# Flamingo block with d = 256: the second attention's steps rebuilt, its norm taken into them

## The chip, the cores and the metric

One core of one Trainium2 chip runs the whole program. The metric is device time in microseconds. The kernel before takes 2113.84 us (median of 3 runs, 2113.75 to 2116.28).

## The reference

`x` is 8 batches x 512 tokens x 256, and a context of the same shape is given. Four sublayers follow one another, each on a layer norm of `x`, each added to `x` times the tanh of a gate:

```
x = x + tanh(g_xattn[0]) * mlstm(layernorm(x), ctx)          # 4 heads
x = x + tanh(g_ffn[0])   * bitnet(layernorm(x))              # 256 -> 1024 -> 256
x = x + tanh(g_xattn[1]) * attention(layernorm(x), ctx)      # the part that changes
x = x + tanh(g_ffn[1])   * experts(layernorm(x))             # 8 experts, top 2
```

The attention has 16 heads of 64, all in fp32:

```
qp = einsum('btm,em->bte', q, Wq);  kvp = einsum('btm,em->bte', kv, Wkv)
scores = einsum('bhid,bhjd->bhij', qh, k) * 64 ** -0.5
attn = softmax(scores);  out = einsum('bhij,bhjd->bhid', attn, v)
return einsum('bte,de->btd', out, W0)
```

## The kernel before

The phases run one behind the other, with a barrier between them: the first norm, mLSTM, bitnet, the norm of the attention (`norm_phase` with tag n2), `attention_phase`, router, experts, combine. `x` stays in SBUF (`k.x`), and the normalized and transposed rows of all batches in `k.xnT`.

Precision comes from halves: a value is split into a high part (rounded to fp32r, a one-pass type of TensorE) and a low part (the rest), and a product is made of three fp32r products. The split weights of k and v are made by GpSimd during the bitnet phase (`split`, L1036) and lie in DRAM as `w_halves`. q's projection is a plain fp32 product of `k.xnT`.

`attention_phase` (L1251) runs 64 steps (8 batches x 8 pairs of heads). In a step a pair has 8 units: 2 heads x 4 tiles of 128 query rows. A unit is: two fp32r products of 512 columns into a bank of scores (L1404, L1405), the row maximum on VectorE (L1544), the exponential with its sum on ScalarE (L1486), the reciprocal on VectorE (L1548), the multiplication on GpSimd (L1612), four transposes on TensorE (L1412), and the copy of the transposed tile out of PSUM, on ScalarE for even units (L1492) and on VectorE for odd ones (L1553). `scores` of unit i is followed by `turn` of unit i - 3.

Between the units of step s stand the projections of step s + 1: q at unit 0, k at 1, v at 3, the transposes of v at 7 (two PSUM banks `at_proj`), and the end of step s - 1: the products with v (`weigh_v`) at 4 and 5, and the output projection (`output`) at 6. Projections are split by ScalarE (`hi`, L1479) and VectorE (`lo`, L1537, which subtracts the high half). The high and low halves of k are copied to the other 64 partitions by DMA (`k_again`, L1322), so that the stack of q's halves meets them in one product of 128 rows.

The order in each engine is written out by hand and each engine works its queue in order; semaphores join the queues. A wait of one instruction thus holds all that stands behind it on its engine.

Of the kernel before, what the change touches and what calls it, by code (L numbers as in the profile page):

```python
# [15 lines left out]
P = 128  # L16
# [6 lines left out]
H1 = 16  # L23
# [37 lines left out]
def stand_alone(eng, k):  # L61


    eng.sem_inc(k.passed, 1)


class Core:


    def __init__(self, nc, ctx):  # L70
# [5 lines left out]
        self.w_halves = nc.dram_tensor("w_halves", (H1 // 2, P, 2, DC, 2 * P), F32, kind="Internal").ap()  # L76
# [735 lines left out]
def bitnet_phase(nc, k, d, bw):  # L812
# [8 lines left out]
    with ctx:  # L821
# [26 lines left out]
        w_kv = sb("w_kv", [P, DC, 2 * P])  # L848
        w_kv_hi = sb("w_kv_hi", [P, DC, 2 * P], F32R)
# [13 lines left out]
        with nc.Block() as block:  # L863
            @block.sync
            def _(sp):
                def halves(b, first):
                    if not first:
                        sp.wait_ge(halves_out, 32 * b)
                    sp.dma_start(w_kv[:], d["w_qkv"][bass.ds(b, 1), :, P:3 * P].rearrange("a (c p) n -> p (a c) n", p=P)
                                 ).then_inc(kv_in, 16)  # L870
                    for h, (src, done) in enumerate(((w_kv_hi[:].bitcast(F32), hi_done), (w_kv[:], lo_done))):
                        sp.wait_ge(done, b + 1)
                        dst = k.w_halves[bass.ds(b, 1), :, h, :, :].rearrange("a p c n -> p (a c n)")
                        sp.dma_start(dst, src.rearrange("p c n -> p (c n)")).then_inc(halves_out, 16)
# [4 lines left out]
                sp.wait_ge(halves_out, 32 * B)  # L879
# [130 lines left out]
            def _(pool):  # L1010
# [25 lines left out]
                def split(b):  # L1036
                    pool.wait_ge(kv_in, 16 * (b + 1))
                    stand_alone(pool, k)
                    pool.tensor_scalar(w_kv_hi[:], w_kv[:], 1.0, 1.0, ALU.mult, ALU.mult).then_inc(hi_done, 1)
                    pool.wait_ge(hi_done, b + 1)  # L1040
                    stand_alone(pool, k)
                    pool.tensor_tensor(w_kv[:].bitcast(F32R), w_kv[:], w_kv_hi[:].bitcast(F32),
# [208 lines left out]
def attention_phase(nc, k, d, ctx_hi, ctx_lo):  # L1251

# [4 lines left out]
    TI = 2 * NT  # L1263
    with ctx:
        wq = sb("w_q", [P, DC, P])
        wkv = sb("w_kv_halves", [P, 2, DC, 2 * P], F32R)
        w0 = sb("w_0", [P, D])
# [3 lines left out]
        vT = sb("v_T", [P, S])  # L1271
        v = sb("v", [P, 2, NT, P])
        pr = sb("probs", [P, 4, S])
        pT = sb("probs_T", [P, 2, 2, NT, S])
        oT = sb("o_T", [P, S])
        nmax = sb("neg_max", [P, TI])
        sums = sb("sums", [P, TI])
        rinv = sb("inverse_sums", [P, TI])
        jp = [ps(f"proj{i}", [P, S]) for i in range(2)]
        sp_ = [ps(f"scores{i}", [P, S]) for i in range(2)]  # L1280
        tp = [ps(f"turned{i}", [P, NT, P]) for i in range(2)]
        op = ps("out", [P, S])
        wp = ps("w0_out", [P, S])
# [995 lines left out]
```

## Time and profile before

| | |
|---|---|
| median of 3 runs | 2113.84 us |
| profiled execution: its own time | 2113.66 us |
| profiled execution: span, first to last instruction | 2111.9 us |
| TensorE busy in the span | 1766.7 us (84%) |
| VectorE / ScalarE / GpSimd busy | 1385.3 / 1034.2 / 715.5 us |
| mean granted TensorE clock | 0.895 |

Busy is the time in which an engine executes. For TensorE the ends of products are modelled and neighbours overlap, so the spacing from start to start says what a product costs. The granted clock is a share of full speed: 1.00 is 2.4 GHz, 0.50 is 1.2 GHz. Of the span, 61 us (442.4 to 503.3) lie between the end of bitnet and the first row maximum of the attention, and 1145 us are the 64 steps.

### The profile page before, as it was taken

The page shows a single profiled execution, that of the slowest core. Times are in us where ns is not written, and L with a number is a line of the kernel's source. Part 1 is how long each engine was busy: PE and PEld are TensorE (multiplying, and loading weights), DVE is VectorE, ACT ScalarE, POOL GpSimd, SP SyncE. Part 2 cuts the span into 40 slices and gives each one's busy share as a digit, 9 for nine tenths or more (in the row PEclk, how much of TensorE's full clock was granted, in tenths as well). Part 3 has the DMA queues.
Part 4 walks back from the last instruction along what each step waited for, and adds up shares of the span by engine and source line. Part 5 has one row for each costly group of instructions (what it writes and reads, how often), then busy time and mean ns, then how long its engine had stood idle before and what let it go on. Part 6 is the DMA issues. An engine that isn't in the chain of part 4 may idle for free. (4 is left out here: it accounts for less than half of the span.)

```text
span 2111.9 us, 36212 instructions
## 1 busy us (share of the span) xinstructions
PE 1766.7 (84%) x9354; PEld 1268.3 (60%) x9355; DVE 1385.3 (66%) x3196; ACT 1034.2 (49%) x2200; POOL 715.5 (34%) x859
## 2 busy tenths in 40 slices
PE   6578346647999999999999999999999652999990
PEld 3468323434666666666666666666666441888880
DVE  5457778875777777777777777777777563344445
ACT  1333267745666666666666666666666221222220
POOL 2034655643323333333333333233333275222220
PEclk9766668868999999999999999999999755999995
DMA  6333001123222222222222222222222135222227
GB/s 237 77 111 111 15 15 45 39 87 92 65 70 72 72 75 75 72 75 75 72 74 75 75 74 66 70 72 71 75 75 72 43 132 183 67 68 68 69 64 246
DMA packets 119875, 173.53 MB, mean 82 GB/s; under 512 B 13920, under 2 KB 77792, under 8 KB 119584
## 3 DMA queue, kind: packets, MB, share of 16 engines
q1 hardware_dynamic: 108560, 151.17, 24.9%
q0 software_dynamic: 6480, 17.74, 2.2%
q10 hardware_dynamic: 4800, 4.20, 0.6%
q8 instruction: 16, 0.26, 0.1%
q14 instruction: 19, 0.16, 0.0%
HBM read 112.00 MB, written 27.43 MB: 66 GB/s over the span
## 5 line engine op out<-in xcount | busy, mean ns | idle before, releaser
L1612 POOL TENSOR_SCALAR at_probs<-at_probs,at_inverse_sums 128x512 f32<-128x512 f32 x512 | 354.5, 692 | 807.4 <-DVE at_inverse_sums L1548 799.6
L1486 ACT ACTIVATE at_probs<-at_scores,at_neg_max 128x512 f32<-128x512 f32 x512 | 352.7, 689 | 406.6 <-DVE at_neg_max L1544 403.3
L1544 DVE TENSOR_REDUCE at_neg_max<-at_scores 128x1 f32<-128x512 f32 x512 | 351.5, 686 | 262.4 <-PE at_scores L1405 258.3
L1412 PE MATMUL at_turned<-ident,at_probs 128*128 128x128 f32 x2048 | 306.5, 272 | 1.7 <-ACT at_probs_T L1492 1.3
L1412 PEld LDWEIGHTS at_turned<-ident,at_probs 128*128 128x128 f32 x2048 | 254.4, 140 | 71.8 <-POOL at_probs L1612 2.2
L1404 PE MATMUL at_scores<-at_k_hi_twice,at_q_stack 128*128 128x512 f32 x512 | 263.4, 514 | 3.9 <-ACT at_probs L1486 2.5
L1423 PE MATMUL at_out<-at_probs_T,at_v 128*64 128x512 f32 x1024 | 249.2, 608 | 0.8 <-issue 0.8
L1405 PE MATMUL at_scores<-at_k_lo_twice,at_q_stack 128*128 128x512 f32 x512 | 202.6, 396 | 0.0
L1404 PEld LDWEIGHTS at_scores<-at_k_hi_twice,at_q_stack 128*128 128x128 f32 x512 | 96.4, 188 | 132.0 <-ACT at_probs L1486 105.8
L1553 DVE COPY at_probs_T<-at_turned 128x512 f32<-128x512 f32 x256 | 171.9, 671 | 1.1 <-PE at_turned L1412 1.1
L1367 PE MATMUL at_proj<-ctx_hi,at_w_kv_halves 128*128 (+1 forms) x512 | 171.3, 415 | 1.4 <-DVE at_q_stack L1537 1.4
L1492 ACT ACTIVATE at_probs_T<-at_turned 128x512 f32<-128x512 f32 x256 | 150.5, 588 | 0.8 <-PE at_turned L1412 0.8
L2098 ACT ACTIVATE ex_hidden<-ex_h_psum 128x512 f32<-128x512 f32 x71 | 42.4, 597 | 206.1 <-PE ex_h_psum L2049 206.1
L2018 POOL DMA_INDIRECT expert_result<-ex_y,ex_result_numbers x71 | 68.1, 959 | 218.9 <-DVE ex_result_numbers L2123 165.9
L2065 PE MATMUL ex_y_psum<-route_w,ex_hidden_T 128*128 x568 | 134.5, 380 | 0.9 <-DVE ex_hidden_T L2113 0.9
L1367 PE MATMUL at_proj<-xnT,at_w_q 128*128 (+1 forms) x256 | 122.2, 600 | 5.5 <-DMA at_w_q<-in_w_qkv 5.5
L1537 DVE SCALAR_TENSOR_TENSOR at_q_stack<-at_proj,at_q_stack 64x512 fp32r<-64x512 f32 x128 | 88.2, 689 | 55.2 <-ACT at_q_stack L1479 54.3
L1423 PEld LDWEIGHTS at_out<-at_probs_T,at_v 128*64 128x64 f32 x1024 | 62.7, 137 | 96.9 <-issue 96.9
L2065 PEld LDWEIGHTS ex_y_psum<-route_w,ex_hidden_T 128*128 128x128 f32 x568 | 102.4, 190 | 12.2 <-issue 1.1
L1405 PEld LDWEIGHTS at_scores<-at_k_lo_twice,at_q_stack 128*128 128x128 f32 x512 | 97.1, 190 | 19.9 <-issue 15.1
L2108 DVE TENSOR_TENSOR ex_rows_T_lo<-ex_rows_turned,ex_rows_T_hi 128x256 fp32r<-128x256 f32 x71 | 30.1, 424 | 111.7 <-ACT ex_rows_T_hi L2091 111.7
L1367 PE MATMUL at_proj<-ctx_lo,at_w_kv_halves 128*128 (+1 forms) x256 | 101.2, 395 | 0.0
(263 smaller groups left out, 3249.1 us busy)
## 6 DMA issues: line engine op xcount, KB each, us to landing
at_w_kv_halves<-w_halves SPq DMA_DIRECT2D x65, 512.0 KB, 3.4
at_k_hi_twice<-at_k_hi_twice SPq DMA_DIRECT2D x128, 128.0 KB, 2.3
at_k_lo_twice<-at_k_lo_twice SPq DMA_DIRECT2D x128, 128.0 KB, 2.3
ex_rows<-expert_in SPq DMA_DIRECT2D x72, 128.5 KB, 2.1
at_w_q<-in_w_qkv SPq DMA_DIRECT2D x65, 128.0 KB, 2.2
gate_raw_weights<-M_rows SPq DMA_DIRECT2D x16, 512.0 KB, 4.6
at_w<-in_w SPq DMA_DIRECT2D x64, 128.0 KB, 2.1
x_res<-in_x SPq DMA_DIRECT2D x8, 512.0 KB, 5.1
```

Source lines behind the costliest of these rows:

```text
L1367: last = pe.matmul(jp[bank][:], w, x, start=(n == 0), stop=(n == len(products) - 1))
L1404: pe.matmul(sp_[i % 2][:], lhs, kh[:, u, hd, :], start=True, stop=False)
L1405: pe.matmul(sp_[i % 2][:], lhs, kl[:, u, hd, :], start=False, stop=True).then_inc(scored, 1)
L1412: last = pe.transpose(tp[i % 2][:, j, :], pr[:, i % 4, j * P:(j + 1) * P], k.ident[:])
L1423: last = pe.matmul(op[HALVES[hd], :], v[:, u, j, HALVES[hd]], pT[:, u, hd, j, :], start=(j == 0), stop=(j == NT - 1))
L1486: act.activation(pr[:, i % 4, :], sp_[i % 2][:], ACT.Exp, bias=nmax[:, i:i + 1], accum_out=sums[:, i:i + 1]).then_inc(exped, 1)
L1492: act.activation(pT[:, u, i // NT, :, m * P:(m + 1) * P], tp[i % 2][:], ACT.Copy).then_inc(even_copied, 1)
L1537: last = dve.scalar_tensor_tensor(out=dst[to, u, hd, :], in0=jp[bank][HALVES[hd], :], scalar=scale, in1=his[HALVES[hd], u, hd, :].bitcast( ...
L1544: dve.tensor_reduce(nmax[:, i:i + 1], sp_[i % 2][:], AX.X, ALU.max, negate=True).then_inc(maxed, 1)
L1553: dve.tensor_copy(pT[:, u, i // NT, :, m * P:(m + 1) * P], tp[i % 2][:]).then_inc(odd_copied, 1)
L1612: pool.tensor_scalar(pr[:, i % 4, :], pr[:, i % 4, :], rinv[:, i:i + 1], 1.0, ALU.mult, ALU.mult).then_inc(normed, 1)
L2065: last = pe.matmul(yp[u][:], hT[:, u, f, :], ro.w2[:, bass.ds(e, 1), f, :], start=(f == 0), stop=(f == FC - 1))
```

## The change

The norm phase n2 is gone. `attention_phase` is written anew:

- Loops run over batches with the 8 pairs written out (`batches`). A step has four tiles m = 0 to 3 of 128 query rows; both heads of a tile go together (head 1, then head 0), each head with banks of its own (`scores_a`, `scores_b`) and one bank of transposes (`turned0` for head 0, copied by ScalarE; `turned1` for head 1, copied by VectorE). One reciprocal serves both heads.
- `turn` of tile m stands behind `scores` of tile m + 2.
- The norm of the next batch is spread over pairs 0 to 3 on VectorE (`token_stats`, `mean_and_var`, `normalize`); its transposes and halves stand in pairs 4 and 5 (`turn_xn`).
- q is projected from halves as well: 6 fp32r products of 512 columns in place of 2 fp32 ones. v is projected straight into token rows for four pairs at a time (`v_pass`), so v is not transposed. The halves of the context are made for one batch at a time.
- The projections of q, k and v share one PSUM bank (`jp`, in the rows `at_proj`) and stand behind tile 0, tile 2 and tile 3.
- The products with v stand in one run behind `scores` of tile 2, as 16 products of 256 columns in place of 8 of 512; the output projection is in two halves, behind tile 3 and behind tile 0 of the next step. They share the bank `op`.
- In bitnet, GpSimd now splits q's weights too (768 columns in place of 512), into three DRAM tensors.

The diff, cut to its core (TensorE's steps, then ScalarE's and VectorE's):

```diff
-        w_kv = sb("w_kv", [P, DC, 2 * P])
+        w_qkv = sb("w_qkv", [P, DC, 3 * P])
...
-                norm_phase(nc, k, "n2", d=d, ctx_halves=(hi, lo))
-                attention_phase(nc, k, d, hi, lo)
+            attention_phase(nc, k, d)
...
+                def turn(n, m, i):
+                    hd, j = 1 - i // NT, i % NT
+                    if j == 0:
+                        pe.wait_ge(normed, 2 * n + 1 + i // NT)
+                        if not (isinstance(n, int) and n == 0):
+                            pe.wait_ge((a_copied, b_copied)[hd], n)
+                    last = pe.transpose(tp[hd][:, j, :], pr[:, m, hd, j * P:(j + 1) * P], k.ident[:])
...
+                def weigh_v(b, p, s):
+                    pe.wait_ge(a_copied, NT * (s + 1))
+                    pe.wait_ge(b_copied, NT * (s + 1))
...
+                        scores(b, p, 0)
+                        if old:
+                            for i in range(2 * NT):
+                                turn(n - 2, 2, i)
+                        if xn_too:
+                            turn_xn(b + 1, p - 4, jp, t)
+                        if older:
+                            output((p - 2) % PAIRS, s - 2, 1)
+                        if new and not xn_too:
...
+                                q_pass(b2, p2, w2, i)
+                        scores(b, p, 1)
+                        if old:
+                            for i in range(2 * NT):
+                                turn(n - 1, 3, i)
...
+                        scores(b, p, 2)
+                        if old:
+                            weigh_v(b1, p1, s - 1)
+                        if new:
+                            pe.wait_ge(q_lo, s + 2)
...
+                                k_pass(b2, p2, w2, i, jp)
+                        for i in range(2 * NT):
+                            turn(n, 0, i)
+                        scores(b, p, 3)
+                        for i in range(2 * NT):
+                            turn(n + 1, 1, i)
+                        if old:
...
+                            output(p1, s - 1, 0)
+                        if more_v:
+                            if new:
+                                pe.wait_ge(k_lo, s + 2)
...
+                                v_pass(g3, j3, w3, i, jp)
...
+                        exponents(n + 2, 2)
+                        if old:
                             copy_o(s - 1)
+                        if new:
+                            hi_of_heads(k_psum, s + 2, jp, kh, u2, k_hi, 1.0)
+                        copy_turned(n, 0, s)
...
+                        invert(n, 0)
+                        row_max(n + 1, 1)
+                        if new and not xn_too:
+                            lo_of_heads(q_hi, s + 2, jp, qs, qs, u2, True, q_lo, HD ** -0.5)
+                        if old:
+                            copy_turned(n - 1, 3, s - 1)
...
+                        if new:
+                            lo_of_heads(k_hi, s + 2, jp, kh, kl, u2, False, k_lo, 1.0)
+                        copy_turned(n, 0, s)
+
+                        invert(n + 2, 2)
+                        row_max(n + 3, 3)
+                        copy_turned(n + 1, 1, s)
```

On TensorE, around the products with v, before (a step's units 4 and 5; at_turned are the transposed probabilities, at_out the product with v):

```order
L1404 MATMUL at_scores<-at_k_hi_twice,at_q_stack 128x512 [waits at_exped]
L1405 MATMUL at_scores<-at_k_lo_twice,at_q_stack 128x512
L1412 MATMUL at_turned<-ident,at_probs 128x128 [waits at_odd_copied,at_normed]
L1412 MATMUL at_turned<-ident,at_probs 128x128 x3
L1423 MATMUL at_out<-at_probs_T,at_v 64x512 [waits at_v_sb,at_x_added,at_odd_copied,at_even_copied]
L1423 MATMUL at_out<-at_probs_T,at_v 64x512 x3
```

On TensorE, the same place in the changed kernel (from the products with v of the step before to the transposes of tile 1; at_proj<-at_context_hi is the projection of k):

```order
L1435 MATMUL at_out<-xnT,at_v 64x256 [waits at_v_sb,at_x_added,at_b_copied,at_a_copied]
L1435 MATMUL at_out<-xnT,at_v 64x256 x15
L1379 MATMUL at_proj<-at_context_hi,at_w_qk 128x512 [waits at_c_lo,at_q_lo]
...
L1421 MATMUL at_turned<-ident,xnT 128x128 [waits at_b_copied,at_normed]
L1421 MATMUL at_turned<-ident,xnT 128x128 x3
L1421 MATMUL at_turned<-ident,xnT 128x128 [waits at_a_copied,at_normed]
L1421 MATMUL at_turned<-ident,xnT 128x128 x3
L1412 MATMUL at_scores_b<-at_k_hi_twice,at_q_stack 128x512 [waits at_exped]
```

The two runs of products with v have become one, k's projection follows it directly, and the transposes of a tile now take both heads, each waiting for that head's copy of the tile before.

On VectorE, before, around the low half of q and of k (at_neg_max is the row maximum, at_probs_T the copy of a transposed unit):

```order
L1544 TENSOR_REDUCE at_neg_max<-at_scores 128x1 [waits at_scored]
L1548 RECIPROCAL at_inverse_sums<-at_sums 128x1 [waits at_exped]
L1534 REGISTER_ALU
L1537 SCALAR_TENSOR_TENSOR at_q_stack<-at_proj,at_q_stack 64x512 [waits at_q_hi]
L1537 SCALAR_TENSOR_TENSOR at_q_stack<-at_proj,at_q_stack 64x512
L1543 REGISTER_ALU
L1544 TENSOR_REDUCE at_neg_max<-at_scores 128x1 [waits at_scored]
L1548 RECIPROCAL at_inverse_sums<-at_sums 128x1 [waits at_exped]
L1553 COPY at_probs_T<-at_turned 128x4x128 [waits at_turned]
L1537 SCALAR_TENSOR_TENSOR at_k_lo_twice<-at_proj,at_k_hi_twice 64x512 [waits at_k_hi]
L1537 SCALAR_TENSOR_TENSOR at_k_lo_twice<-at_proj,at_k_hi_twice 64x512
```

On VectorE, the same place in the changed kernel (tile 1, then the end of tile 2; the copy is named xnT, whose space the probabilities now use):

```order
L1660 TENSOR_REDUCE at_neg_max<-at_scores_b 128x1 [waits at_scored]
L1658 REGISTER_ALU
L1660 TENSOR_REDUCE at_neg_max<-at_scores_a 128x1 [waits at_scored]
L1644 REGISTER_ALU
L1647 SCALAR_TENSOR_TENSOR at_q_stack<-at_proj,at_q_stack 64x512 [waits at_q_hi]
L1647 SCALAR_TENSOR_TENSOR at_q_stack<-at_proj,at_q_stack 64x512
L1663 REGISTER_ALU
L1667 COPY xnT<-at_turned 128x4x128 [waits at_turned]
...
L1647 SCALAR_TENSOR_TENSOR at_k_lo_twice<-at_proj,at_k_hi_twice 64x512 [waits at_k_hi]
L1647 SCALAR_TENSOR_TENSOR at_k_lo_twice<-at_proj,at_k_hi_twice 64x512
L1665 ISA [waits at_turned]
L1667 COPY xnT<-at_turned 128x4x128 [waits at_av]
```

The copy of tile 3 now stands behind two row maxima and the low half of q, and the copy of tile 0 behind the low half of k.

## Rows read from the trace of the kernel before

**Rows 1.** The page's first part: busy time and share of each engine.

```profile
PE 1766.7 (84%) x9354; PEld 1268.3 (60%) x9355; DVE 1385.3 (66%) x3196; ACT 1034.2 (49%) x2200; POOL 715.5 (34%) x859
```

**Rows 2.** Busy time by stretch: attention's start, then its steps (clock behind POOL).

```profile
489.50:502.50 13.00, 7.30 (x20) 3.93 (x20) 3.45 (x5) 4.25 (x6) 0.00 (x0) 0.78 0.43 119
502.50:1652.00 1149.50, 1144.89 (x5844) 770.67 (x5844) 833.32 (x1721) 719.69 (x1658) 354.51 (x512) 1.00 0.26 72
```

**Rows 3.** Waits of TensorE, 520 to 1640 us: us in total, times, longest.

```profile
PE at_scores L1404 <- ACT at_probs L1486: 1.5, 1, 1.5
```

**Rows 4.** Timeline of TensorE in one step: start, duration, engine, line.

```profile
1100.10 0.39 PE L1404 MATMUL at_scores<-at_k_hi_twice,at_q_stack 128*128 128x512 f32 x1
1100.33 0.40 PE L1405 MATMUL at_scores<-at_k_lo_twice,at_q_stack 128*128 128x512 f32 x1
1100.56 0.60 PE L1412 MATMUL at_turned<-ident,at_probs 128*128 128x128 f32 x4
1101.09 1.94 PE L1423 MATMUL at_out<-at_probs_T,at_v 128*64 128x512 f32 x8
...
1103.30 0.40 PE L1405 MATMUL at_scores<-at_k_lo_twice,at_q_stack 128*128 128x512 f32 x1
...
1106.93 1.03 PE L1433 MATMUL at_w_out<-at_w,at_o_T 128*128 128x256 f32 x4
1107.80 1.03 PE L1433 MATMUL at_out<-at_w,at_o_T 128*128 128x256 f32 x4
...
1110.90 1.88 PE L1367 MATMUL at_proj<-xnT,at_w_q 128*128 x4
...
1112.85 0.40 PE L1405 MATMUL at_scores<-at_k_lo_twice,at_q_stack 128*128 128x512 f32 x1
1113.09 0.60 PE L1412 MATMUL at_turned<-ident,at_probs 128*128 128x128 f32 x4
1113.44 0.71 PE L1367 MATMUL at_proj<-ctx_hi,at_w_kv_halves 128*128 x2
...
1118.12 0.40 PE L1404 MATMUL at_scores<-at_k_hi_twice,at_q_stack 128*128 128x512 f32 x1
```

**Rows 5.** Timeline of VectorE and ScalarE in that step; idle before in brackets.

```profile
1102.56 0.67 DVE L1553 COPY at_probs_T<-at_turned 128x512 f32<-128x512 f32 x1
...
1103.73 0.69 DVE L1544 TENSOR_REDUCE at_neg_max<-at_scores 128x1 f32<-128x512 f32 x1 [0.50 <-PE at_scores L1405]
...
1104.46 0.69 ACT L1486 ACTIVATE at_probs<-at_scores,at_neg_max 128x512 f32<-128x512 f32 x1 [0.36 <-DVE at_neg_max L1544]
...
1113.51 1.19 ACT L1479 ACTIVATE at_q_stack<-at_proj 64x512 fp32r<-64x512 f32 x2
...
1114.73 1.39 DVE L1537 SCALAR_TENSOR_TENSOR at_q_stack<-at_proj,at_q_stack 64x512 fp32r<-64x512 f32 x2 [0.68 <-ACT at_q_stack L1479]
```

**Rows 6.** Timeline: first instruction of the norm n2, last one of the attention.

```profile
442.56 1.41 DVE L190 BATCH_NORM_STATS2 n_stats<-x_res 128x6 f32<-128x256 f32 x4 [0.44 <-PEq L863]
...
1661.17 0.74 DVE L1566 SCALAR_TENSOR_TENSOR x_res<-at_out,tanh_gates,x_res 128x512 f32<-128x512 f32 x1
```

**Rows 7.** Tile `at_neg_max`: row maxima, ns min/median/max, first and last start in us.

```profile
L1544 DVE TENSOR_REDUCE at_neg_max<-at_scores x512: 671/690/693, 503.3 to 1647.9; 128x1 f32<-128x512 f32 x171
```

**Rows 8.** DMA issues by line: queue, count, KB each, median us to landing.

```profile
at_k_lo_twice<-at_k_lo_twice SPq DMA_DIRECT2D x128, 128.0 KB, 2.3
...
route_w<-in_w SPq DMA_DIRECT2D x1, 4096.0 KB, 20.2
```

**Rows 9.** Groups by line, GpSimd: busy us, mean ns, idle before.

```profile
L1042 POOL TENSOR_TENSOR bn_w_kv<-bn_w_kv,bn_w_kv_hi 128x512 fp32r<-128x512 f32 x8 | 10.2, 1273 | 1.5 <-POOL bn_w_kv_hi L1039 1.5
```

**Rows 10.** TensorE busy, granted clock, DMA by stretch: end of bitnet, end of attention.

```profile
426.00:429.50 3.50, 2.32 (x22) 1.00 0.00 0
429.50:433.00 3.50, 1.46 (x18) 1.00 0.00 0
433.00:436.50 3.50, 2.38 (x20) 0.60 0.31 118
```

More of the change, by code:

```diff
@@ new lines, in pass_of, with q_pass @@
+                def pass_of(bank, weights, x, n, done):
+                    h, half = ((0, 0), (1, 0), (0, 1))[n % 3]
+                    c = n // 3
+                    last = pe.matmul(bank[:], weights[h][c], x[half][c], start=(n == 0), stop=(n == 5))
+                    if n == 5:
+                        last.then_inc(done, 1)
+                def q_pass(b, p, w, n):
+                    weights = [[wqk[:, p % 2, 0, h, c, :] for c in range(DC)] for h in range(2)]
+                    x = [[t[:, w, c, :] for c in range(DC)] for t in (xh, xl)]
+                    pass_of(jp, weights, x, n, q_psum)
@@ new lines, in k_pass, with v_pass @@
+                def k_pass(b, p, w, n, bank):
+                    weights = [[wqk[:, p % 2, 1, h, c, :] for c in range(DC)] for h in range(2)]
+                    x = [[t[:, w, c, :] for c in range(DC)] for t in (ch, cl)]
+                    pass_of(bank, weights, x, n, k_psum)
+                def v_pass(g, j, w, n, bank):
+                    at = slice(g * GP_ * P, (g + 1) * GP_ * P)
+                    c, (h, half) = n // 3, ((0, 0), (1, 0), (0, 1))[n % 3]
+                    last = pe.matmul(bank[:], (ch, cl)[half][:, w, c, j * P:(j + 1) * P], wv[:, h, c, at],
+                                     start=(n == 0), stop=(n == 5))
+                    if n == 5:
+                        last.then_inc(v_psum, 1)
@@ L1465, in after @@
-                def after():
-                    for i in range(TI - 3, TI):
-                        turn(NSTEP - 1, i, False)
-                    weigh_v(NSTEP - 1, 1, 0)
-                    weigh_v(NSTEP - 1, 1, 1)
-                    output(NSTEP - 1, 1)
-                steps(pe, before, body, after)
+                    pe.wait_ge(w_in[0], 16)
+                    pe.wait_ge(c_lo, 2)
+                    for j, bank in enumerate((sA[0], sA[1], op)):
+                        for n in range(6):
+                            v_pass(0, j, 0, n, bank)
@@ L1474, in _ @@
+                def after():
+                    s, b, p = NSTEP - 1, B - 1, PAIRS - 1
+                    for i in range(2 * NT):
+                        turn(NP - 2, 2, i)
+                    output(p - 1, s - 1, 1)
+                    for i in range(2 * NT):
+                        turn(NP - 1, 3, i)
+                    weigh_v(b, p, s)
+                    output(p, s, 0)
+                    output(p, s, 1)
+                batches(pe, before, body, after)
             @block.scalar
@@ L1525, in after @@
-                def after():
-                    copy_turned(NSTEP - 1, 1, TI - 2)
-                    copy_o(NSTEP - 1)
-                steps(act, before, body, after)
+                    act.wait_ge(c_in, 16)
+                    for c in range(DC):
+                        act.activation(ch[:, 0, c, :], craw[:, c, :], ACT.Copy).then_inc(c_hi, 1)
+                    for j, bank in enumerate((sA[0], sA[1], op)):
+                        copy_v(j, 0, j, bank)
+                    hi_of_heads(k_psum, 1, sB[0], kh, 0, k_hi, 1.0)
```

612 lines of the change are left out of this document (353 added, 259 removed).

## The prediction

> **What bounds the kernel now.** I read the shares of the engines first, then the stretches, then TensorE's waits, then one step as a timeline. TensorE leads with 1766.7 us [rows 1]. The stretches show why: in the attention's steps it is busy 1144.89 of 1149.50 us at clock 1.00 [rows 2], and in 1120 us of them it waited once, for 1.5 us [rows 3]. VectorE is busy 833 us there, ScalarE 720: they have slack. So a step costs what TensorE's instructions cost, 18.02 us from 1100.10 to 1118.12 [rows 4]. The second place is the 60.7 us from the start of the norm (442.56) to the first row maximum (503.3) [rows 6, 7].
>
> **TensorE's own work in a step, before.** From start to start, at full clock [rows 4]: an fp32r product of 512 columns 0.233 us (1100.10 to 1100.33, rounded); four transposes 0.35 (1113.09 to 1113.44); four fp32 instructions of 256 columns 0.87 (1106.93 to 1107.80), thus 0.215 each; the q projection 1.72 (1110.90 to 1112.85, less 0.23 for a score product); half a run of products with v 1.98 (1101.09 to 1103.30, less 0.23), and the transposes ahead of it take 0.53 in place of 0.35, together 2.16. This is 5 slots of 0.43: the heads run side by side, one slot apart, so a run of n pairs costs n + 1 slots. Sum: 28 fp32r products 6.52, q 1.72, 36 transposes 3.15, products with v 4.32, output 1.72, together 17.43; the missing 0.6 is the change from transposes to something else, some 0.08 each time.
>
> **After.** 16 score products and 18 of projections, 34 x 0.233 = 7.92; 33 transposes a step on average 2.89; output 1.72; products with v in one run of 16 pairs at 0.215, 17 slots, 3.65; changes 0.35. Together 16.5 us, 1.5 less than now. If this bounded, the steps would lose 64 x 1.5 = 96 us.
>
> **What is late next.** Each engine works its queue in order, so I follow one steady step through the written order, t = 0 at the first score product. Handovers from rows: a row maximum starts 0.43 after the start of the second score product (1103.30 to 1103.73), so 0.66 after the first; ScalarE follows VectorE by 0.04 and VectorE follows ScalarE by 0.03 [rows 4, 5]. For another engine to TensorE I take 0.13, an estimate between the 0.03 to 0.04 of these rows and 0.3; both ends are in the range below.
>
> - Tile 0: scores 0.93, transposes of tile 2 0.79 (before fp32), output 0.87, q 1.40: TensorE starts tile 1 at 3.99.
> - Tile 1: the first row maximum starts at 4.65. VectorE then has, in this order, two maxima (0.72 + 0.70), the low half of q (1.39 [rows 5], ready since ScalarE made the high half from 4.2 to 5.4) and only then the copy of tile 3's transposes (0.67 [rows 5]), with gaps 3.5 us: done at 8.15, seen at 8.28. TensorE has scores 0.93, transposes 0.70 and scores of tile 2 0.93 to do and stands before the products with v at 6.6. They need that copy. **First new wait: 1.7 us.**
> - Products with v 3.63, k 1.4: k's bank is complete at 13.47. From here a second chain: high half of k on ScalarE 1.19, low half on VectorE 1.39 [rows 5], and behind it in VectorE's queue the copy of tile 0's transposes 0.67, with handovers 3.5 us: seen at 16.95. TensorE has only transposes of tile 0 (0.78) and scores of tile 3 (0.93) to do, and stands at 15.0 before the transposes of tile 1, which need the bank that this copy frees. **Second new wait: 1.9 us.**
> - Transposes of tile 1 0.79, output 0.87, v 1.40: the next step starts at 20.0.
>
> So the cycle is 7.05 us of TensorE (transposes of tile 1 to scores of tile 1), 4.3 of VectorE, 5.2 of products with v and k, 3.5 of splitting k and copying: 20.0 us, 2.0 more than 18.02. The other chains are later than nothing: the copy of k's low half by DMA is issued at 16.1 and 16.7 and takes 2.3 [rows 8], landed by 19.0; v's bank is copied and x added with over 0.8 us to spare; GpSimd's multiplications end 2 us or more ahead of their transposes. The norm's work on VectorE in pairs 0 to 3 stands ahead of the low half of k, where VectorE waits some 5 us: nothing. In pairs 4 and 5 q moves behind tile 1; the first wait shrinks to 0.6 and ScalarE has q's and k's high halves closer together: 19.9 by the same walk.
>
> Bounds of the step: with consecutive VectorE operations overlapping as well as they ever do, every handover at 0.03, 19.3; with handovers at 0.3 and 5% on the operations, 20.9.
>
> **Sum.** The steps now take 1144.6 us between the first and last row maximum (503.3 to 1647.9 [rows 7], 13.3 ahead of the attention's last instruction [rows 6]). 62 full steps of 18.02 are 1117.2, the short first and last ones 27.4. Then: 62 x 20.0 = 1240 and for the short ones, which lack one of the waits or both, 25: 1265, plus 120. The end behind it (two tiles of both heads, one bank for the output halves) plus 2.5, between 0 and 6. The start: halves of v's weights are 1 MB, at the 20.2 us for 4 MB [rows 8] some 5 us behind the context, so at 451; one batch's norm is ready by then; 24 products at half clock 0.43 each, 10.3; then in a row transposes, halves, q, halves of q (1.0 + 2.6 + 2.6 + 2.6): first row maximum near 471 in place of 503.3, minus 32, between 22 and 40. GpSimd's split in bitnet grows by half, 0.95 us eight times by 1273 ns for the larger operation and half as much for the other [rows 9]; GpSimd has room there except in the last batch: plus 1, between 0 and 8. Together 120 + 2.5 - 32 + 1 = +92. The profiled execution took 2113.66 us, the median of the runs is 2113.84, so no correction is due: **2206 us**, and 2155 to 2270 with the bounds of the step and of the start.
>
> **The rivals.**
>
> 1. *TensorE's work still sets the step* (faster). The place is the two copies on VectorE; if they weren't on the path, the step would be 16.5 us: 2113.7 - 62 x 1.5 - 32 + 3.5 = 1992 us. For it: TensorE's work does shrink, and VectorE and ScalarE are busy only 833 and 720 us of the 1149.5 [rows 2]. Against: both copies stand in VectorE's queue behind operations that wait, and the durations are measured. It decides at a step of 18.55 us: the two waits, which I put at 3.6 us, would have to sum to under 2.1.
> 2. *The clock falls in the new waits.* Now TensorE hardly pauses in the steps. At the end of bitnet it was busy 2.32 of 3.5 us with the clock at 1.00, then 1.46 of 3.5, and behind that the mean clock of a stretch was 0.60, a mix of the two levels [rows 10]. If a wait let the clock fall to half for the 3.5 us of such a stretch, the work in it, all on the cycle, would take 1.75 us longer: 62 x 1.75 = 108 if it came once in each step, 2314 us; in part of the steps less. For it: the second wait stands among transposes, with little else near it. Against: the pauses of the first two stretches of [rows 10] didn't stop the clock at once, and each wait is followed by dense work (the products with v, or output and v). The Trainium skill, "TensorE: Matmul & The Clock Gate", section "A second HAM failure mode: psum-queue depth-cycling", says that frequent short idling between groups of products was enough to make the clock swing between its two levels: a rule against this change, and by it rival 2 is the outcome. [Rows 10] agree only in the last stretch.
> 3. *The weights of the shorter products with v aren't hidden.* There are twice as many loads, each under half the columns. If each slot grew from 0.215 to 0.35, 17 slots add 2.3 us on the path: 2206 + 143 = 2349 us. Against: the fp32 output products of 256 columns run at 0.215 with full 128-column loads [rows 4]. The Trainium skill, same page, section "LDWEIGHTS (loading the stationary operand)", makes the load time follow the number of columns; as an estimate from that page two loads of 64 take 107 ns, which fits a slot. No run here shows it yet.
>
> **How the numbers follow.** My forecast 0.63; rival 1 0.10; rival 2 in full or in part 0.19; rival 3 0.05; 0.03 for a step between 18.0 and 19.3, from VectorE overlapping more than any row shows, which is still mostly slower. The range reaches 2150 on the low side and 2320 on the high side, so that rival 2 is in and rival 1 and 3 are out. 0.2% (4 us) is about what a measurement of this kernel can tell from no change. Faster 0.11, within 0.2% 0.01, slower 0.88.
>
> **What would show it.** In the changed profile's waits: the products with v (L1435) waiting for VectorE's copy (L1667) for about 1.7 us in some 48 steps of 64 and 0.6 in the others, and the transposes (L1421) waiting for the same line for about 1.9 us once a step; TensorE's busy share in the steps about 82%; 20.0 us from step to step; first row maximum near 471. Wrong if these waits are under 1 us each, if the clock in the steps is below 1.00 (rival 2), or if 32 product instructions with v last over 4.2 us (rival 3).

## The result, and the profile after

The changed kernel takes 2225.56 us (median of 4 runs, 2222.07 to 2226.36), the kernel before in the same session 2115.06 us (4 runs): ratio 1.052, 95% interval 1.050 to 1.0536. It is 110 us slower; the forecast was 2206 us. The first part of the page (busy us, share, instructions; then the clock that was granted, in tenths, by fortieths of the span) and the two queues that bring code:

```profile
span 2224.3 us, 36346 instructions
PE 1717.6 (77%) x10236; PEld 1356.6 (61%) x10251; DVE 1331.4 (60%) x2894; ACT 1031.0 (46%) x2194; POOL 720.4 (32%) x872
...
PEclk9766578879999999999999999999999955899995
...
q8 instruction: 79, 1.29, 0.2%
q14 instruction: 72, 0.59, 0.1%
```

Against [rows 1], TensorE has 49 us less to do and the span is 112.4 us longer (2111.9 before): it waits. For what, its waits in the whole span tell (total us, times, longest):

```profile
PE at_turned L1421 <- DVE xnT L1667: 109.0, 63, 2.3
PE at_out L1435 <- ACT xnT L1574: 63.2, 47, 1.4
PE at_scores_b L1412 <- issue: 6.0, 4, 2.8
PE at_turned L1421 <- issue: 5.8, 2, 3.2
```

In [rows 3] there was one wait in 1120 us; now there are two in nearly every step. One of them names ScalarE's copy L1574. A step around 940 us shows who was last (start, duration, engine, line; idle before in brackets):

```profile
936.29 0.69 DVE L1660 TENSOR_REDUCE at_neg_max<-at_scores_b 128x1 f32<-128x512 f32 x1 [1.04 <-PE at_scores_b L1413]
...
936.90 0.68 DVE L1660 TENSOR_REDUCE at_neg_max<-at_scores_a 128x1 f32<-128x512 f32 x1
...
937.61 1.39 DVE L1647 SCALAR_TENSOR_TENSOR at_q_stack<-at_proj,at_q_stack 64x512 fp32r<-64x512 f32 x2
...
938.45 0.59 ACT L1574 ACTIVATE xnT<-at_turned 128x512 f32<-128x512 f32 x1
939.03 0.69 DVE L1667 COPY xnT<-at_turned 128x512 f32<-128x512 f32 x1
...
939.92 3.67 PE L1435 MATMUL at_out<-xnT,at_v 128*64 128x256 f32 x32 [1.39 <-ACT xnT L1574]
...
943.52 0.72 PE L1379 MATMUL at_proj<-at_context_hi,at_w_qk 128*128 128x512 f32 x2
...
945.21 1.20 ACT L1553 ACTIVATE at_k_hi_twice<-at_proj 64x512 fp32r<-64x512 f32 x2 [0.97 <-PE at_proj L1379]
...
946.43 1.39 DVE L1647 SCALAR_TENSOR_TENSOR at_k_lo_twice<-at_proj,at_k_hi_twice 64x512 fp32r<-64x512 f32 x2 [5.33 <-ACT at_k_hi_twice L1553]
...
947.86 0.69 DVE L1667 COPY xnT<-at_turned 128x512 f32<-128x512 f32 x1
...
948.70 1.06 PE L1421 MATMUL at_turned<-ident,xnT 128*128 128x128 f32 x8 [1.72 <-DVE xnT L1667]
```

ScalarE's copy ended at 939.04, VectorE's at 939.72; the products with v start at 939.92. So VectorE's was late, behind two maxima and the low half of q, and the name in the bracket is the inferred one. The second wait is the copy of tile 0 behind the low half of k.

Where the 112.4 us of span come from:

| | before | after | difference |
|---|---|---|---|
| start to the first statistics of the attention's norm | 442.6 | 448.5 | +5.9 |
| from there to the first row maximum | 60.7 | 26.0 | -34.7 |
| first to last row maximum | 1144.6 | 1285.1 | +140.5 |
| rest | | | +0.7 |

Of the first row only 2.3 us lie in bitnet, from its first TensorE instruction to these statistics (170.7 us before, 173.0 after); the other 3.6 stand ahead of it (it begins at 271.84 and 275.44), in phases that the change leaves as they were. More on this at e8.

The first statistics in VectorE's timeline, and the row maxima by tile (ns min/median/max, first and last start):

```profile
448.46 1.41 DVE L1680 BATCH_NORM_STATS2 at_stats<-x_res 128x6 f32<-128x256 f32 x4 [0.32 <-PEq L865]
```

```profile
L1660 DVE TENSOR_REDUCE at_neg_max<-at_scores_b x256: 667/690/693, 474.4 to 1758.8; 128x1 f32<-128x512 f32 x128
L1660 DVE TENSOR_REDUCE at_neg_max<-at_scores_a x256: 677/680/693, 475.2 to 1759.5; 128x1 f32<-128x512 f32 x128
```

One steady step, by TensorE's starts: the first score product of tile 0 and of tile 1, the products with v and the transposes of tile 1 with the waits ahead of them, k's projection and what follows it, and the first score product of the next step:

```profile
1099.64 0.40 PE L1412 MATMUL at_scores_b<-at_k_hi_twice,at_q_stack 128*128 128x512 f32 x1
...
1103.72 0.39 PE L1412 MATMUL at_scores_b<-at_k_hi_twice,at_q_stack 128*128 128x512 f32 x1
...
1108.01 3.67 PE L1435 MATMUL at_out<-xnT,at_v 128*64 128x256 f32 x32 [1.40 <-ACT xnT L1574]
1111.61 0.73 PE L1379 MATMUL at_proj<-at_context_hi,at_w_qk 128*128 128x512 f32 x2
...
1113.11 1.03 PE L1421 MATMUL at_turned<-ident,xnT 128*128 128x128 f32 x8
...
1116.79 1.06 PE L1421 MATMUL at_turned<-ident,xnT 128*128 128x128 f32 x8 [1.73 <-DVE xnT L1667]
...
1119.94 0.39 PE L1412 MATMUL at_scores_b<-at_k_hi_twice,at_q_stack 128*128 128x512 f32 x1
```

Start to start 20.30 us. Less the waits (1.40 and 1.73), TensorE's own part is 17.17 us. In pairs 4 and 5 of a batch a step takes 19.44.

The rest of the steps' 140.5 us stands at two places. The loop body (two batches, 16 steps) runs three times; where it goes back, near 952 and 1281 us, all engines stand without a releaser:

```profile
953.50 0.49 PE L1412 MATMUL at_scores_b<-at_k_hi_twice,at_q_stack 128*128 128x512 f32 x1 [1.49 <-issue]
953.55 0.60 ACT L1558 ACTIVATE at_v<-at_proj 128x512 f32<-128x512 f32 x1 [2.17 <-issue]
955.16 0.17 DVE L1654 RECIPROCAL at_inverse_sums<-at_sums 128x2 f32<-128x2 f32 x1 [3.74 <-issue]
...
957.96 1.76 PE L1421 MATMUL at_turned<-ident,xnT 128*128 128x128 f32 x7 [3.17 <-issue]
```

Four steps take 88.58 us there (899.33 to 987.91) and 87.20 us at the second place (1248.34 to 1335.54), in place of 81.2: 7.4 and 6.0 us. The windows (busy us of TensorE, weight loads, VectorE, ScalarE, GpSimd; then clock, DMA share, GB/s) with the branch and without:

```profile
950.00:1000.00 50.00, 38.95 (x222) 29.97 (x222) 27.32 (x51) 24.31 (x57) 14.86 (x21) 0.93 0.24 66
...
1100.00:1150.00 50.00, 42.37 (x264) 32.98 (x264) 32.80 (x60) 29.00 (x68) 15.30 (x23) 1.00 0.19 54
```

### The profile page after: what moved, and what is told of

It reads as the page before. It is cut to its first block and busy times, and to the rows that moved or that the text cites. A ratio compares the mean times of both kernels' runs of the same rounds, so it can differ in the third digit from the quotient of the medians.

```text
span 2224.3 us, 36346 instructions
## 1 busy us (share of the span) xinstructions
PE 1717.6 (77%) x10236; PEld 1356.6 (61%) x10251; DVE 1331.4 (60%) x2894; ACT 1031.0 (46%) x2194; POOL 720.4 (32%) x872
## 3 DMA queue, kind: packets, MB, share of 16 engines
q8 instruction: 79, 1.29, 0.2%
## 5 line engine op out<-in xcount | busy, mean ns | idle before, releaser
L1783 POOL TENSOR_SCALAR xnT<-xnT,at_inverse_sums 128x512 f32<-128x512 f32 x512 | 348.1, 693 | 932.1 <-DVE at_inverse_sums L1654 931.7
L1421 PE MATMUL at_turned<-ident,xnT 128*128 128x128 f32 x2048 | 268.4, 274 | 114.9 <-DVE xnT L1667 109.0
L1421 PEld LDWEIGHTS at_turned<-ident,xnT 128*128 128x128 f32 x2048 | 234.4, 141 | 168.0 <-issue 142.0
L1566 ACT ACTIVATE xnT<-at_scores_b,at_neg_max 128x512 f32<-128x512 f32 x256 | 176.0, 687 | 337.5 <-DVE at_neg_max L1660 330.5
L1435 PE MATMUL at_out<-xnT,at_v 128*64 128x256 f32 x2048 | 235.1, 382 | 69.3 <-ACT xnT L1574 63.2
L1660 DVE TENSOR_REDUCE at_neg_max<-at_scores_b 128x1 f32<-128x512 f32 x256 | 174.3, 681 | 114.2 <-PE at_scores_b L1413 113.5
L1667 DVE COPY xnT<-at_turned 128x512 f32<-128x512 f32 x256 | 175.5, 685 | 10.8 <-PE at_turned L1421 7.4
L1660 DVE TENSOR_REDUCE at_neg_max<-at_scores_a 128x1 f32<-128x512 f32 x256 | 174.1, 680 | 0.1
L1566 ACT ACTIVATE xnT<-at_scores_a,at_neg_max 128x512 f32<-128x512 f32 x256 | 173.7, 679 | 0.0
L1574 ACT ACTIVATE xnT<-at_turned 128x512 f32<-128x512 f32 x256 | 152.5, 596 | 7.3 <-PE at_turned L1421 5.7
```

The lines of the kernel that those rows point to most:

```text
L1421: last = pe.transpose(tp[hd][:, j, :], pr[:, m, hd, j * P:(j + 1) * P], k.ident[:])
L1435: last = pe.matmul(op[HALVES[hd], g * 2 * P:(g + 1) * 2 * P], v[:, p // GP_, j, at:at + HD], pT[:, g, hd, j, :], start=(j == 0), stop=(j = ...
L1566: act.activation(pr[:, m, hd, :], bank[:], ACT.Exp, bias=nmax[:, m, hd:hd + 1], accum_out=sums[:, m, hd:hd + 1]).then_inc(exped, 1)
L1574: act.activation(pT[:, m // 2, 0, :, at], tp[0][:], ACT.Copy).then_inc(a_copied, 1)
L1660: dve.tensor_reduce(nmax[:, m, hd:hd + 1], bank[:], AX.X, ALU.max, negate=True).then_inc(maxed, 1)
L1667: dve.tensor_copy(pT[:, m // 2, 1, :, at], tp[1][:]).then_inc(b_copied, 1)
```

## The experiments

Theory: two copies of turned scores stand too late in VectorE's queue, and the loop's branches cost the rest. Rivals: TensorE's new instruction mix or its clock, or something behind the copies (the transfer of k's low half) that binds as soon as they are gone. Times are medians; each ratio is to the kernel before on the same chip, whose median lay between 2115.1 and 2118.5 us, so that differences of two or three us between runs of different chips say nothing.

### The copy of tile 0 ahead of the low half of k (e1)

```diff
+copy_turned(n, 0, s)                # VectorE
 lo_of_heads(k_hi, s + 2, jp, kh, kl, u2, False, k_lo, 1.0)
-copy_turned(n, 0, s)
```

> One edit on VectorE: the copy of tile 0's transposes stands ahead of the low half of k, not behind it. Theory (the cycle runs through the two copies in VectorE's queue): the wait of the transposes for that copy, 1.7 us in each of 62 steps, goes. The next step's scores then have to wait for the DMA copy of k's low half, which lands some 2.9 us after VectorE has made it; that leaves a step of 19.2 us in place of 20.3, and 2157 us in all (2118 if the DMA doesn't bind). Rival (the paired softmax chain of maxima, exponentials and multiplications sets the step, and the copies are late because of it): the wait moves to another instruction and the time stays within 5 us of 2225.

2174.79 us, ratio 1.0282 (1.025 to 1.0313). The transposes no longer wait, 51 us come back; the transfer takes over part, in the six batches of the loop under its own name and in the first and the last batch under the name issue:

```profile
PE at_out L1435 <- ACT xnT L1574: 63.1, 47, 1.4
PE at_scores_b L1412 <- DMA at_k_lo_twice<-at_k_lo_twice: 41.8, 48, 2.3
PE at_scores_b L1412 <- issue: 18.3, 16, 2.8
```

This places the second wait. The gain was 18 us short of the expected one: the low half starts later by one copy and the new wait is 0.87 us a step. The first score product now waits 60.1 us in place of 6.0, 54 more for the 109 that the transposes no longer wait.

### The copy of tile 3 ahead of the low half of q, on VectorE (e2) and then on ScalarE too (e3)

```diff
 row_max(n + 1, 1)                   # VectorE
-lo_of_heads(q_hi, ...)              # low half of q
 copy_turned(n - 1, 3, s - 1)
+lo_of_heads(q_hi, ...)
```

> One edit on VectorE: the copy of tile 3's transposes stands ahead of the low half of q in all steps (it does so already in pairs 4 and 5). Theory: the products with v then wait for ScalarE's copy of the other head, which in the trace ends 0.7 us earlier than VectorE's; the wait shrinks by 0.6 to 0.7 us in 48 steps, 31 us less, 2195 us. Rival (softmax chain): no change, 2225 us. A third view, that the wait of 1.4 us is ScalarE's as the trace's releaser says: no change either, since ScalarE's order is as it was.

2190.46 us, ratio 1.0345 (1.0318 to 1.0372). The products with v waited 0.64 us in the mean in place of 1.34 (63.2 in 47), and now for ScalarE in truth:

```profile
PE at_turned L1421 <- DVE xnT L1667: 109.2, 63, 2.2
PE at_out L1435 <- ACT xnT L1574: 32.2, 50, 0.9
```

So an edit on VectorE alone halved a wait that the profile puts down to ScalarE: VectorE's copy had been the last. The next kernel moves ScalarE's copy too:

```diff
+copy_turned(n - 1, 3, s - 1)        # ScalarE
 exponents(n + 1, 1)
-copy_turned(n - 1, 3, s - 1)
```

> The edit of the run before, and on ScalarE the copy of tile 3's transposes ahead of tile 1's exponentials. Theory: both copies are done 1.5 us earlier, the first new wait is gone but for 0.2 us in 48 steps, and shorter in pairs 4 and 5: 62 steps lose 1.3 us in the mean, 2143 us. The second wait (the transposes of tile 1) stays at 1.7 us. Rival (softmax chain): the exponentials of tile 1 come later by this edit, so the time is equal or longer, 2225 us or more.

2148.77 us, ratio 1.0151 (1.0124 to 1.0178). The wait of the products with v is gone, and that of the transposes stays as it was (109.1 us in 63). So the two waits are separate and each costs its length.

### All three copies moved (e4)

> All three edits together: both copies ahead of the low halves on VectorE, tile 3's copy ahead of the exponentials on ScalarE. Theory: both waits go, 1.4 and 1.7 us in a step. What is late next is the chain from the products with v over k's projection, its halves and the DMA copy of the low half to the next step's scores, which gives a step of 17.5 us and 2060 us in all; if that DMA doesn't bind, TensorE's own work does, a step of 17.0 and 2030 us. Rival (softmax chain): 2225 us within 5.

2102.57 us, ratio 0.9926 (0.9899 to 0.9952): 0.7% faster than the kernel before, but 43 us short of the expected 2060. The step is 18.0 us, some 17.1 and a wait (in the first and last batch, 16 times and 18.6 us, it is named issue again):

```profile
PE at_scores_b L1412 <- DMA at_k_lo_twice<-at_k_lo_twice: 43.1, 48, 2.7
```

The transfer was held too cheap. In one step: the low half ends at 1146.24, its two transfers are issued from 1146.27 to 1147.37, and the product starts at 1149.42, 3.2 us behind the low half.

```profile
1144.85 1.39 DVE L1647 SCALAR_TENSOR_TENSOR at_k_lo_twice<-at_proj,at_k_hi_twice 64x512 fp32r<-64x512 f32 x2
...
1146.27 1.10 SPq L1334 DMA_DIRECT2D at_k_lo_twice<-at_k_lo_twice  x2
...
1149.42 0.49 PE L1412 MATMUL at_scores_b<-at_k_hi_twice,at_q_stack 128*128 128x512 f32 x1 [0.90 <-DMA at_k_lo_twice<-at_k_lo_twice]
```

### More work in front of the product that needs k (e7, e9)

The output's second half goes ahead of the first scores of a step (e7):

```diff
+output((p - 2) % PAIRS, s - 2, 1)   # TensorE, behind all three moves
 scores(b, p, 0)
 ...
-output((p - 2) % PAIRS, s - 2, 1)
```

> On top of the run with all three copies moved (2102.6 us): on TensorE the second half of the output projection stands ahead of tile 0's scores, not behind tile 2's transposes. That run's trace shows scores of tile 0 waiting 0.76 to 0.89 us in nearly each step for the DMA copy of k's low half. Theory: 0.87 us of independent products ahead of them fill the wait; a step falls from 18.0 to 17.2 us, 62 x 0.85 = 53 us less, 2050 us. Rival (the waits seen on TensorE are only where another bound, VectorE's order, shows): the row maxima of tile 0 come later and the time stays near 2103.

2096.41 us, ratio 0.991 (0.9883 to 0.9936): the wait for the transfer went, and 6 us with it in place of the 50 (3 us by the two ratios, whose intervals overlap). The half of the output moved forward now waits for the addition of the other half, which stands behind two maxima and a copy on VectorE:

```profile
PE at_out L1445 <- DVE x_res L1675: 36.5, 61, 1.9
```

So the addition goes ahead of that copy (e9):

```diff
 row_max(n + 3, 3)                   # VectorE, in addition
+add_out(b if p >= 1 else b - 1, s - 1, 0)
 copy_turned(n + 1, 1, s)
-add_out(b if p >= 1 else b - 1, s - 1, 0)
```

> Edit: as e7, and on VectorE the addition of the output's first half (add_out of tile 0 of the step before) stands ahead of the copy of the turned tile 1 of the next step. Theory: in e7 the second half of the output waits 0.55 us a step, in about 61 steps, for that addition, which stands behind two row maxima and the copy on VectorE; moved ahead of the copy it ends sooner and the wait goes. The step falls from 17.73 to about 17.2 us and the time from 2096 by about 31 us to 2065 us. Rival: the copy of tile 1, now later, or the transfer of the low half of k becomes the late one, and TensorE waits about as long elsewhere: 2090 us or more.

2067.44 us, ratio 0.9769 (0.9753 to 0.9786), as expected. Now TensorE bounds the steps, with 17.17 us each (18.4 in pairs 4 and 5, where it waits some 0.5 us for the low half of the normalized rows):

```profile
1000.00:1100.00 100.00, 100.00 (x620) 77.31 (x620) 74.60 (x141) 65.73 (x152) 36.68 (x52) 1.00 0.27 69
```

### Another way: products with v in two runs around k's projection (e5, e11, e12)

```diff
-weigh_v(b1, p1, s - 1)              # TensorE, behind all three moves
+weigh_v(b1, p1, s - 1, (0,))
 for i in range(6):
     k_pass(b2, p2, w2, i, jp)
+weigh_v(b1, p1, s - 1, (1,))
```

> On top of the run with all three copies moved (2102.6 us): the products with v are two runs again, with k's projection between them. Theory: k's projection, its halves and their DMA copy start 1.8 us earlier, so the DMA wait of 0.8 us goes; the second run costs a slot of 0.215 us and a change of 0.1 to 0.2 us more. A step of 17.5 us, 31 us less, 2072 us: less gained than by the moved output projection, which costs TensorE nothing. Rival: the one run was the change's gain, and two runs cost more than they free: 2103 us or above.

2149.4 us, ratio 1.0153 (1.0132 to 1.0174): 47 us worse than with one run, where 31 better was expected. ScalarE's rows show why. The copy of the attention's output needs the second run and stands ahead of k's high half, whose bank was complete near 1052.1:

```profile
1054.03 0.60 ACT L1583 ACTIVATE at_o_T<-at_out 128x512 f32<-128x512 f32 x1 [1.84 <-PE at_out L1436]
1054.52 1.18 ACT L1556 ACTIVATE at_k_hi_twice<-at_proj 64x512 fp32r<-64x512 f32 x2
```

So k's high half goes ahead (e11):

```diff
-copy_o(s - 1)                       # ScalarE
 hi_of_heads(k_psum, s + 2, jp, kh, u2, k_hi, 1.0)
+copy_o(s - 1)
```

> Edit: as e5 (products with v in two runs around k's projection, copies placed as in e4), but on ScalarE the high half of k stands ahead of the copy of the attention's output. Theory: e5 missed since the copy of the output, which needs the second run of products, stood ahead of k's high half on ScalarE; with the order turned k's halves start 1.8 us sooner than in e4 and the 0.8 to 0.9 us wait for the transfer of k's low half goes: step about 17.5 us, 2072 us (e4: 2103). Rival: two runs of products cost more than one, whatever ScalarE's order: 2103 us or more.

2116.76 us, ratio 1.0003 (0.9991 to 1.0015): 33 us back, and the wait for the transfer still there (37.4 us in 48). By the number the rival held; the rows say otherwise. The same fault had moved to VectorE, where the copy of tile 0, whose transposes stand behind the second run, is ahead of the low half of k:

```profile
1112.20 1.19 ACT L1556 ACTIVATE at_k_hi_twice<-at_proj 64x512 fp32r<-64x512 f32 x2
...
1114.77 0.69 DVE L1672 COPY xnT<-at_turned 128x512 f32<-128x512 f32 x1 [2.99 <-PE at_turned L1421]
1115.38 1.38 DVE L1652 SCALAR_TENSOR_TENSOR at_k_lo_twice<-at_proj,at_k_hi_twice 64x512 fp32r<-64x512 f32 x2
```

The low half began 1.99 us behind the end of its high half.

The last edit (e12):

```diff
+lo_of_heads(k_hi, s + 2, jp, kh, kl, u2, False, k_lo, 1.0)   # VectorE
 copy_turned(n, 0, s)
-lo_of_heads(k_hi, s + 2, jp, kh, kl, u2, False, k_lo, 1.0)
```

> Edit: as e11, but on VectorE the low half of k stands again ahead of the copy of the turned tile 0. Theory: e11 missed because on VectorE the copy of tile 0, which needs the transposes that stand behind the second run of products, was ahead of k's low half, so that the low half started at 1115.38 us though its high half had ended at 1113.39. Turned round, the transfer is issued 1.9 us sooner, the copy of tile 0 starts as before (its transposes end near 1114.8) and the wait of 0.76 us a step for the transfer goes: step near 17.5 us, about 2070 us (e11: 2117). Rival: two runs of products cost more by themselves or the copy of tile 0 now holds up the transposes of tile 1: 2105 us or more.

2060.96 us, ratio 0.9736 (0.9714 to 0.9758), 56 us less by turning two rows of VectorE round, and the fastest kernel of the case by its median (its interval overlaps those of e9 and e10). Low half and copy follow each other on VectorE, and in the stretches no wait for the transfer is left:

```profile
1015.05 1.39 DVE L1652 SCALAR_TENSOR_TENSOR at_k_lo_twice<-at_proj,at_k_hi_twice 64x512 fp32r<-64x512 f32 x2 [2.14 <-ACT at_k_hi_twice L1556]
1016.47 0.69 DVE L1672 COPY xnT<-at_turned 128x512 f32<-128x512 f32 x1
```

A stretch's sums, and then TensorE from the first run of products with v to the transposes behind the second:

```profile
1000.00:1100.00 100.00, 99.79 (x610) 76.62 (x612) 74.39 (x143) 65.89 (x153) 37.13 (x52) 1.00 0.26 68
```

```profile
1027.46 1.95 PE L1436 MATMUL at_out<-xnT,at_v 128*64 128x256 f32 x16
...
1032.81 1.09 PE L1421 MATMUL at_turned<-ident,xnT 128*128 128x128 f32 x8
```

A step takes 17.22 us, 18.53 in pairs 4 and 5 (where q's low half and tile 0's bank are waited for, 0.3 us each). Two runs do cost something by themselves: from the first run to these transposes it is 5.35 us, and 5.10 in the changed kernel with one run (1108.01 to 1113.11). This 0.25 us a step is far less than what they free, so the rival falls. The step is still as short as e9's, since e9's order isn't free either: with the output half ahead of tile 0's scores TensorE needs 4.53 us from the last product of v's projection to tile 1's scores, and 4.29 here, where the expectation of e5 had put the moved half at nothing. This order has the copy of tile 0 where the changed kernel had it, at the place of the second wait. With k's projection half a run earlier it is harmless but for the 0.3 us in pairs 4 and 5.

### The loop over batches written out (e6, e10)

```diff
-body(0, 0, True, False)
-with eng.Fori(0, (B - 2) // 2) as i: ...
+for b in range(B): body(b, b % 2, b == 0, b == B - 1)
```

> The changed kernel with the loop over batches written out (8 bodies in a row, no branch back). In the changed kernel's trace every engine stands still without a releaser around the two branches back (near 952 and 1278 us), 6 to 7 us each, and the way into the loop and out of it cost 1 to 3 us. Theory (the code at a branch's target is not there yet): 15 to 18 us less than 2225.6, 2209 us, and TensorE's waits of issue inside the steps are gone. Rival (what costs is the amount of code that is fetched, not the branch): as much code is run through as before, so 2225 us or above.

2210.61 us, ratio 1.0437 (1.0416 to 1.0457): 15 us less. The stretches without a releaser at the branches are gone; seven short ones, 0.5 to 1.2 us and 5.2 in all, stand ahead of first score products of single steps. The code queues moved nearly as much as before (70 and 59 packets in place of 79 and 72). So the 15 us hang on the going back and not on the amount of code that is fetched; why going back costs them is not shown. The same on e9:

> Edit: as e9, and the loop over batches is written out, so that no branch back is taken between steps. Theory: the two branches back cost 6 to 7 us each with every engine idle, and 1 to 3 us at the loop's entry and end, whatever else the steps wait for: 14 to 17 us less than e9, about 2050 us if e9 comes to 2065. Rival: with shorter steps the fetching of code as such holds engines back, and the gain is under 5 us.

2064.1 us, ratio 0.9755 (0.9739 to 0.9771): 3.3 us less than e9, where 14 to 17 were expected; the rival's number. From the first to the last row maximum e10 takes 1119.8 us and e9 1125.8, 6.0 less (e6: 12.0 less than the changed kernel). TensorE's waits of 10.9 us at the two branches are gone, but new ones stand in 14 steps from 720 to 1550 us, together 9.2 us, before the first score product of a step, which needs k's low half; in that stretch e9 has two of them, 1.1 us:

```profile
738.90 0.48 PE L1409 MATMUL at_scores_b<-at_k_hi_twice,at_q_stack 128*128 128x512 f32 x1 [0.74 <-issue]
```

What holds the low half up? In 14 of 64 steps of e10 the issue of its two transfers took over 1.2 us (usual: 1.1). In 13 of these 14 a packet of code queue q8 moved within 3 us from its start, in the other 50 only in 4. The DMA view of one such stretch, 753 to 756 us (code queue; issues, with the median us to landing):

```profile
q8 instruction: 1, 0.02, 2.2%
...
at_k_lo_twice<-at_k_lo_twice SPq DMA_DIRECT2D x2, 128.0 KB, 3.1
```

Between 770.75 and 773.75 us no code packet moved, and the same two transfers took 2.3 us. So code packets are likely to be what holds the transfers up here, which is the rival's mechanism, but this isn't shown: in e6 q8 packets fell near 12 issues and in e12 near 5, and all 17 stayed short. It stays open.

### A smaller split on GpSimd (e8)

```diff
-pool.tensor_tensor(w_qkv[:]...)                    # 768 columns
+pool.tensor_tensor(w_qkv[:, :, P:3 * P]...)        # 512 columns
```

> The changed kernel with GpSimd's split in bitnet back at 512 columns; q's weights are not split (both halves in DRAM are the unsplit weights, so q is not the reference's), all else and all DMAs as in the changed kernel. In the traces the larger split takes 0.83 + 1.80 us in place of 0.62 + 1.27, 0.74 more per batch, and bitnet ends 5.9 us later. Theory (all of it lies on bitnet's path, since the next reciprocal root and rounding stand behind it in GpSimd's queue): 5.9 us less, 2219.7 us. Rival (the three times as many small DMAs to DRAM cost it): no change, 2225.6 us.

q's weights are left unsplit here. 2222.18 us, ratio 1.0501 (1.0482 to 1.052): 3.4 us less than the changed kernel, but with an interval that overlaps its 1.050 to 1.0536, so the time alone decides nothing. The traces do, if bitnet is taken by itself. From its first TensorE instruction to the first statistics of the attention's norm it takes 170.7 us before the change, 170.2 here, and 172.1 to 174.6 in the twelve kernels with the larger split (median 172.2, the changed kernel 173.0). So the larger split costs bitnet about 2 us, and the small transfers to DRAM, which this kernel keeps, cost nothing that shows. The theory had 5.9 us because it took the whole shift of the norm's start for bitnet's. But bitnet itself begins anywhere from 271.9 to 277.4 us in those twelve kernels, whose phases ahead of it are the same; the kernel before, with 271.84, was at the early end. The rest of the 5.9 us is this spread.

## Why the prediction was right, and where its sizes missed

- **Mechanism.** Both waits are there, for the operations named, the first 50 times (47 under ScalarE's name, 3 under VectorE's) and the second 63 times, and the kernel is slower although TensorE has less to do. Moving the copies removes them one by one, without a change of TensorE's instructions.
- **TensorE's own step was put 0.7 us too low.** Forecast 16.5, measured 17.17 as 20.30 less its waits; e9 and e12, with other orders, show 17.17 and 17.22 bare. The sum of durations in [rows 4] left out some changes: scores of tile 1 to the products with v less the wait take 2.89 against 2.61, the stretch of tiles 0 and 3 behind k 1.95 against 1.71, k itself 1.50 against 1.40, transposes of tile 1 to scores of the next tile 1 7.23 against 7.05. Part of this is a matter of reading: a wait in the profile counts from the modelled end of the last product (0.40 long, but 0.23 to the next start).
- **The waits were a bit too long, the cycle was nearly right.** First wait 1.40 for 1.7, second 1.73 for 1.9. A wait ends when the other engine is done, so work of TensorE that the sum left out ahead of it shortens the wait and not the cycle. From the start of tile 1's scores to the products with v the walk gave 4.29, and the rows show 1103.72 to 1108.01, 4.29; to the hundredth this is luck, as VectorE took 3.43 from its first maximum to the end of the copy for 3.5, and TensorE followed 0.20 later for 0.13. From k's first product to the transposes of tile 1 the walk gave 5.04 (11.91 to 16.95) and the rows show 5.18, 0.10 of it from k itself. The other 0.18 us stand where TensorE alone sets the pace, in the 7.23 for 7.05 above. Together 20.3 for 20.0.
- **Pairs 4 and 5:** 19.44 for 19.9; the first wait was to be 0.6 there and is nothing.
- **The term that was missing:** two branches back, 13.4 us in the steps. The diff shows the loop of 16 written-out steps; the sum had no term for it. By the starts of tile 0's row maxima the 62 steps that the sum counts took 1256.9 us for 1240: 13.4 at the branches, 3.5 in all else (0.3 more in most, 0.56 less in pairs 4 and 5). The short ends took 28.1 for 25. This makes the 20 us by which 1285.1 exceeds the forecast's 1265, and the whole miss of the result is 20 as well, but only because the other terms cancel: start -2.7, split and what stands ahead of it +4.9, end -1.8.
- **Start:** 26.0 us for 28. v's weights landed at 456.1, 7.7 behind the first statistics where the forecast had 8.4. The 24 products (18 of v, 6 of k) took 7.65 us (456.16 to 463.81) and not 10.3: they began 0.43 apart and ended 0.23 apart, as the granted clock, 0.50 from 456 to 460 us, was 0.92 from 460 to 464. What follows them took 10.6 for 9.7. **GpSimd's split:** about 2 us in bitnet for +1; the +5.9 of the table is inside the bounds of 0 to 8, but most of the rest is the spread between runs that e8 shows. **End:** +0.7 with all else, for +2.5.
- **Rivals.** *TensorE bounds:* false for this order; it needs the copies placed otherwise, and then gives 2061 to 2067 us, not 1992. In e9, of these 75 us some 40 are the step of 17.17 in place of 16.5, 17 the 1.2 us more in pairs 4 and 5, and 15 the branches. *Clock:* it was 1.00 in all stretches of the steps but those with a branch (0.93 and 0.97), with pauses of 1.4 and 1.7 us in each 20.3. The Trainium skill ("TensorE: Matmul & The Clock Gate", section "A second HAM failure mode: psum-queue depth-cycling") tells of a kernel in which TensorE idled briefly and often between groups of products and the clock swung; for pauses of this size the trace doesn't agree with the rule that the prediction took from it. *Weight loads:* 32 products with v took 3.60 us from start to start, against 3.65 by hiding and 4.2 as the bound: hidden.

## What to carry to other kernels

When an engine works in order, look at what each queue holds between a producer and the copy that frees a bank: a cheap copy behind a dependent operation put waits of 1.4 and 1.7 us a step on the path here, on an engine that is only 60% busy. After each reorder read anew what is late next; here it went from VectorE's copy to a transfer to an addition to TensorE, and an order that is bad with one placement (tile 0's copy behind k's low half) is harmless with another. Compare a phase from its own start: the shift of its end can come from what stands ahead of it. Give a loop whose body is long a term of its own in the sum.

## What was unexpected of the hardware

- Going back in a loop of 16 steps' code stopped every engine for some time: 7.4 and 6.0 us a time, 15.0 us in all when written out (3.3 us in e10). Code packets: 79 of 1.29 MB with the loop, 16 of 0.26 MB in the kernel before with short loops.
- A chain from VectorE over a DMA to TensorE costs 3.2 us from the end of VectorE's operation to the product (two issues 1.1, and 2.3 to landing for each) where the landing time alone reads 2.3 [rows 8].
- A wait for two semaphores named the wrong engine: in the step shown the named copy ended 0.68 us before the other, and moving the other alone (e2) shortened the waits so named from 1.34 to 0.64 us in the mean.
